# Decoder layer, 8 cores: the projection stage reordered for the first keys, and its value, cross-attention and output-weight parts made entries of the attention loop

### What does this kernel compute?

```python
x = _layernorm(x + attn(x))        # below
x = _layernorm(x + xattn(x, ctx))  # below
x = _layernorm(x + ffn(x))         # Hadamard, int8 activations, ternary weights, silu(gate) * up, down

# attn: 32 heads of 16; weights int4 by row, activations int4 by chunk (64 tokens) and channel group
result, ch_bias, n = _chunk_decompose(x)
proj = lambda w, wq, b: result @ wq + ch_bias @ w.T + b
Q = proj(q_weight, WQ, q_bias) * HEAD_DIM ** -0.5
K = proj(k_weight, WK, k_bias)
V = proj(v_weight, WV, v_bias)
ctx = einsum('bhqk,bkhd->bqhd', softmax(einsum('bqhd,bkhd->bhqk', Q, K)), V)
out = proj(_chunk_decompose(ctx), o_weight)

# xattn
query = ctx_1024 @ Wq.T + bq
key = ctx_1024 @ Wk.T + bk
attention = softmax(query @ key.T)
x_m = x @ attention.T
```

### What does the change do?

- Both raw weights (q, k) are loaded first, then the transposed ones; a row scale waits for its raw weight alone. The key scale is taken before the levels of x.
- The buffers of the row scale, of the bias split and of their banks are doubled, and the key's row is made before x is rounded.
- TensorE takes two of the four cross-attention energies before the first key projection and two behind it.
- The loop begins with the first keys. The value's bias, row and split, the last two row maxima of the energies and the cross-attention's reciprocal go between its first steps; the divisions go to ScalarE and the additions of the identity to GpSimd.
- The value products, the transposes of the cross-attention and the output weight's row become entries of `MISC_AT`; sums and roundings of the feed-forward weights move to later steps.
- The maxima of a group are written into a 128-column block for each query tile, two transposes put them at their rows, and VectorE adds them to the queries; the copy and the DMA are gone. AHEAD goes from 14 to 10.

```diff
-AHEAD, LAG = 14, 4
+AHEAD, LAG = 10, 4
...
-            MISC_AT = {8 * g - 5: ("nm", g) for g in range(NG)}
-            MISC_AT.update({-10: ("q", 1), -7: ("k", 1), 13: ("q", 2), 15: ("k", 2), 29: ("q", 3), 31: ("k", 3)})
-            MISC_AT.update({min(16 * ct + 21, STEPS + LAG + 1): ("ctx", ct) for ct in range(KD)})
-            MISC_AT.update({9: ("total", 0), 33: ("total", 1)})
-            MISC_AT.update({1: ("turned", 0), 5: ("turned", 1), 7: ("turned", 2), 17: ("turned", 3)})
-            READ_BY = {"nm": lambda i: ("nm_T", i + 1), "q": lambda i: ("y", 2 * i + 1), "k": lambda i: ("y", 2 * i + 2),
+            MISC_AT = {8 * g - 2: ("nm", g) for g in range(NG)}
+            MISC_AT.update({-1: ("q", 1), 0: ("k", 1), 13: ("q", 2), 15: ("k", 2), 29: ("q", 3), 31: ("k", 3)})
+            MISC_AT.update({min(16 * ct + 23, STEPS + LAG + 1): ("ctx", ct) for ct in range(KD)})
+            MISC_AT.update({1: ("v", 1), 3: ("v", 3), 4: ("attn", 0), 5: ("attn", 1), 7: ("attn", 2), 8: ("attn", 3)})
+            MISC_AT.update({9: ("turned", 0), 10: ("turned", 1), 11: ("turned", 2), 12: ("turned", 3)})
+            MISC_AT.update({16: ("rows", 3), 18: ("total", 0), 42: ("total", 1)})
+            READ_BY = {"nm": lambda i: ("nm_added", i + 1), "q": lambda i: ("y", 2 * i + 1), "k": lambda i: ("y", 2 * i + 2),
                        "ctx": lambda i: ("ctx", i + 1), "total": lambda i: ("ws", i + 1),
-                       "turned": lambda i: ("turned", i + 1)}
+                       "turned": lambda i: ("turned", i + 1), "attn": lambda i: ("attn_T", i + 1),
+                       "v": lambda i: ("v", i + 1), "rows": lambda i: ("row_out", 2)}
...
-            SUM_AT = dict(zip((-1, 0, 1, 2, 3, 4, 5, 6, 7, 9, 19, 21, 24, 26, 29, 31), range(LOOPED)))
+            SUM_AT = dict(zip((1, 3, 5, 7, 9, 11, 13, 15, 17, 20, 27, 29, 31, 33, 35, 37), range(LOOPED)))
             SUM_AT.update(zip((68, 69, 70, 71, 72, 73), range(LOOPED, LOOPED + 6)))
-            ROUND_AT = dict(zip((11, 13, 16, 18, 21, 23, 26, 28, 36, 39, 41, 44, 47, 50, 53, 56), range(LOOPED)))
-
-            W_V_AT, V_AT, ROWS_AT, W_O_AT = -9, -5, -3, 7
+            ROUND_AT = dict(zip((19, 21, 23, 25, 27, 29, 31, 33, 43, 45, 47, 49, 51, 53, 55, 57), range(LOOPED)))
+
+            W_V_AT, W_O_AT = 0, 24
...
             def dve_max(dve, m):
                 g, tile = divmod(m, 8)
                 j, qt = head_of(tile)
-                at = QT * j + qt
+                at = ROWS * j + HD * (1 - g % 2)
                 dve.wait_ge(E("s_mm"), m + 1)
-                dve.tensor_reduce(neg_max[:, g % 2, at:at + 1], s_bank[m % 3], AX.X, ALU.max, negate=True).then_inc(E("max"), 1)
+                if m == 0:
+                    dve.wait_ge(E("nm_clear"), 1)
+                if tile == 0 and g > 1:
+                    dve.wait_ge(E("nm_mm"), g - 1)
+                dve.tensor_reduce(neg_max[:, g % 2, qt, at:at + 1], s_bank[m % 3], AX.X, ALU.max, negate=True).then_inc(E("max"), 1)
 
             def pe_nm(pe, g):
                 pe.wait_ge(E("max"), 8 * g + 8)
-                pe.transpose(misc[0:GH * QT, 0:P], neg_max[:, g % 2, :], identf[:]).then_inc(E("nm_mm"), 1)
-
-            def dve_nm_T(dve, g):
+                for qt in range(QT):
+                    last = pe.transpose(misc[:, qt * P:(qt + 1) * P], neg_max[:, g % 2, qt, :], identf[:])
+                last.then_inc(E("nm_mm"), 1)
+
+            def dve_nm(dve, g):
+
+                q = heads_of["q"][g % 4]
                 dve.wait_ge(E("nm_mm"), g + 1)
-                if 16 * g > 0:
-                    dve.wait_ge(E("nm_in"), 16 * g)
-                dve.tensor_copy(nm_T[:], misc[0:GH * QT, 0:P]).then_inc(E("nm_T"), 1)
-
-            def sp_nm(sp, g):
-
-                sp.wait_ge(E("nm_T"), g + 1)
-                at = HD * (1 - g % 2)
-                sp.dma_start(heads_of["q"][g % 4][at:at + ROWS * (GH - 1) + 1:ROWS], nm_T[:]).then_inc(E("nm_in"), 16)
+                dve.tensor_tensor(q[:], q[:], misc[:, 0:TQ], ALU.add).then_inc(E("nm_added"), 1)
 
             def pe_scores_T(pe, n, a):
 
                 g, tile = divmod(n, 8)
                 j, part = head_of(tile)
                 if tile == 0 and a == 0:
-                    pe.wait_ge(E("nm_in"), 16 * (g + 1))
+                    pe.wait_ge(E("nm_added"), g + 1)
...
-            e_attn = early_room[:, 0:KD * S].rearrange("p (k t) -> p k t", k=KD)
+            e_attn = turned
...
-            ROW_BANK, BIAS_BANKS, E_BANK = psum[2], (psum[7], psum[1], psum[7]), psum[3:7]
-            QK_BANK, O_BANK, V_BANK = psum[0:2], psum[6], (psum[3], psum[4], psum[5], psum[3])
+            ROW_BANK, BIAS_BANKS, E_BANK = (psum[2], psum[6], psum[6], misc), (psum[7], psum[1], psum[7]), psum[3:7]
+            QK_BANK, V_BANK = psum[0:2], (psum[6], misc, psum[6], misc)
+
+            def act_divide(act, n):
+
+                act.wait_ge(E("e_rec"), 1)
+                act.activation(e_attn[:, n, :], e_attn[:, n, :], ACT.Copy, scale=e_rec[:, n:n + 1]).then_inc(E("e_divided"), 1)
+
+            def pool_own(pool, n):
+
+                own = e_attn[:, n, n * P:(n + 1) * P]
+                pool.wait_ge(E("e_divided"), n + 1)
+                pool.tensor_tensor(own, own, identf[:], ALU.add).then_inc(E("e_own"), 1)
+
+            def pe_attn(pe, n, bank):
+
+                pe.wait_ge(E("e_own"), KD)
+                for m in range(KD):
+                    last = pe.transpose(bank[:, m * P:(m + 1) * P], e_attn[:, m, n * P:(n + 1) * P], identf[:])
+                last.then_inc(E("attn_mm"), 1)
+
+            def act_attn(act, n, bank):
+                act.wait_ge(E("attn_mm"), n + 1)
+                act.copy(attn_T[:, n, :], bank).then_inc(E("attn_T"), 1)
...
-                    load_w("q")
+                    load_raw("q")
+                    load_raw("k")
+                    load_turned("q")
                     for i, w in enumerate("qkv"):
                         sp.dma_start(b_row[32 * i:32 * i + 1, :], io[w + "b"]).then_inc(E("b_in"), 16)
-                    load_w("k")
+                    load_turned("k")
                     for i, name in enumerate(("xWq", "xWk")):
                         sp.dma_start(xw[:, i], io[name].rearrange("(k p) d -> p k d", p=P)).then_inc(E("xw_in"), 16)
                     for i, name in enumerate(("xbq", "xbk")):
                         sp.dma_start(xb[:, i:i + 1], io[name]).then_inc(E("xw_in"), 16)
                     sp.dma_start(feat, io["ctxT"].rearrange("(k p) t -> p k t", p=P)).then_inc(E("xw_in"), 16)
-                    load_w("v")
-                    for p in range(RING - 2):
-                        sp_piece(sp, p)
+                    load_raw("v")
+                    load_turned("v")
...
                     pool_weight_scaled(pool, 2)
-                    pool_mix(pool, 1)
                     pool_split_rest(pool, 2, CB)
                     pool_split_low(pool, 2, CB)
+                    for n in range(KD):
+                        pool_own(pool, n)
+                    pool_mix(pool, 1)
                     pool_mix(pool, 2)
...
+                    pe_rows(pe, 1, sbc, ROW_BANK[1])
                     pe_bias(pe, 0, x_dec, wT["q"], b_row, BIAS_BANKS[0])
                     pe_bias(pe, 1, x_dec, wT["k"], b_row, BIAS_BANKS[1])
-                    pe_rows(pe, 1, sbc, ROW_BANK)
-
                     pe.wait_ge(E("xw_in"), 16 * 5)
                     for n in range(2):
                         for k in range(2):
                             last = pe.matmul(E_BANK[n], xw[:, n, k, :], feat[:, k, :], start=k == 0, stop=k == 1)
                         last.then_inc(E("xqk_mm"), 1)
+
+                    def energies(ns):
+                        for n in ns:
+                            pe.matmul(E_BANK[n], xqk[:, 0, n * P:(n + 1) * P], xqk[:, 1, :], start=True, stop=True).then_inc(E("e_mm"), 1)
+
                     pe_qk(pe, 0, 0, QK_BANK[0])
                     pe.wait_ge(E("xqk"), 2)
-                    for n in range(KD):
-                        pe.matmul(E_BANK[n], xqk[:, 0, n * P:(n + 1) * P], xqk[:, 1, :], start=True, stop=True).then_inc(E("e_mm"), 1)
+                    energies((0, 1))
+                    pe.wait_ge(E("split0"), 2)
                     pe_qk(pe, 0, 1, QK_BANK[1])
-                    pe_bias(pe, 2, x_dec, wT["v"], b_row, BIAS_BANKS[2])
-                    pe_rows(pe, 2, sbc, ROW_BANK)
-
-                    pe.wait_ge(E("e_own"), KD)
-                    for n in range(KD):
-                        for m in range(KD):
-                            last = pe.transpose(E_BANK[n][:, m * P:(m + 1) * P], e_attn[:, m, n * P:(n + 1) * P], identf[:])
-                        last.then_inc(E("attn_mm"), 1)
-
+                    energies((2,))
+                    pe.wait_ge(E("row_done"), 2)
+                    pe.wait_ge(E("w_scaled"), 2)
+                    energies((3,))
                     pe.wait_ge(E("y"), 2)
...
-                    pe.wait_ge(E("row_done"), 3)
```

(165 more changed lines are left out.)

36 lines of the change are left out of this document (15 added, 21 removed).

### What did one profiled run look like?

One profiled execution on the slowest core, in us unless ns is written; L12 is line 12 of the kernel. 1 busy time (PEld: TensorE's weight loads), 2 busy tenths in 40 slices (PEclk: granted clock), 3 DMA queues, 4 the chain that ended last, 5 costly groups with the idle time before them and its releaser, 6 DMA issues. The chain is left out here.

```text
span 258.1 us, 3544 instructions; the slowest of 8 cores (254.2 to 258.1 us)
## 1 busy us (share of the span) xinstructions
PE 207.0 (80%) x1272; PEld 113.8 (44%) x1272; DVE 171.6 (67%) x330; ACT 127.8 (50%) x239; POOL 87.7 (34%) x86
## 2 busy tenths in 40 slices
PE   0006996943899989998899899975989799999971
PEld 0002122313333546555345455544545588849640
DVE  1845998669882644878977885827685554518873
ACT  0003446261613599777676355579723698601520
POOL 5260034136781420596543566400001950000000
PEclk9999996795756998999899999997599999999998
DMA  6899999910004020045440245150000003330011
GB/s 132 292 306 306 321 341 276 297 40 0 1 6 159 1 80 4 13 152 170 159 150 18 81 168 189 54 165 0 0 0 3 1 2 109 98 121 3 0 41 41
DMA packets 14007, 27.74 MB, mean 107 GB/s; under 512 B 1635, under 2 KB 5155, under 8 KB 13990
## 3 DMA queue, kind: packets, MB, share of 16 engines
q1 hardware_dynamic: 13990, 27.51, 33.5%
HBM read 24.86 MB, written 0.52 MB: 98 GB/s over the span
## 5 line engine op out<-in xcount | busy, mean ns | idle before, releaser
L458 DVE TENSOR_REDUCE neg_max<-banks 128x1 f32<-128x512 f32 x64 | 41.9, 682 | 14.5 <-PE banks L450 14.4
L497 ACT ACTIVATE probs<-banks 128x512 f32<-128x512 f32 x64 | 35.9, 597 | 26.1 <-PE banks L485 26.1
L450 PE MATMUL banks<-k_heads,q_heads 32*128 32x512 f32 x128 | 44.7, 709 | 2.7 <-DVE neg_max L458 2.5
L485 PE MATMUL banks<-q_heads,k_heads 32*128 32x256 f32 x256 | 39.7, 413 | 0.2 <-ACT probs L497 0.2
L571 POOL TENSOR_SCALAR f_raw<-f_raw,f_rec 128x1024 f32<-128x1024 f32 x24 | 27.1, 1138 | 13.6 <-DVE f_rec L566 13.6
L485 PEld LDWEIGHTS banks<-q_heads,k_heads 32*128 32x128 f32 x256 | 24.5, 191 | 5.1 <-issue 2.0
L548 ACT ACTIVATE f_dump<-f_raw 128x1024 bf16<-128x1024 f32 x24 | 25.4, 1061 | 0.3 <-PEq L683 0.3
L584 POOL TENSOR_SCALAR f_int_all<-f_raw 128x1024 bf16<-128x1024 f32 x16 | 16.7, 1044 | 20.9 <-DVE f_raw L577 20.9
L510 PE MATMUL banks<-probs,v_st 128*32 128x256 f32 x256 | 20.8, 400 | 1.6 <-ACT probs L497 0.8
L450 PEld LDWEIGHTS banks<-k_heads,q_heads 32*128 32x128 f32 x128 | 12.9, 200 | 15.2 <-DVE neg_max L458 8.0
L1056 POOL TENSOR_TENSOR rstd<-vare,half 128x1 f32<-128x1 f32 x2 | 1.1, 548 | 44.0 <-DVE vare L1317 44.0
(11 more groups left out here) (238 smaller groups left out, 410.1 us busy)
## 6 DMA issues: line engine op xcount, KB each, us to landing
f_raw<-in_ffn_dram SPq DMA_DIRECT2D x24, 512.0 KB, 4.2
f_raw<-hy SPq DMA_DIRECT2D x16, 128.0 KB
f_int_all<-in_xT_dram SPq DMA_DIRECT2D x4, 256.0 KB, 5.2
f_int_all<-in_q_dram SPq DMA_DIRECT2D x1, 1024.0 KB, 9.3
f_int_all<-in_qT_dram SPq DMA_DIRECT2D x1, 1024.0 KB, 12.2
f_int_all<-in_k_dram SPq DMA_DIRECT2D x1, 1024.0 KB, 13.1
f_int_all<-in_kT_dram SPq DMA_DIRECT2D x1, 1024.0 KB, 16.2
f_raw<-in_v_dram SPq DMA_DIRECT2D x1, 1024.0 KB, 11.1
```

The lines of the kernel that those rows point to most:

```text
L450: pe.matmul(s_bank[m % 3], heads_of["q"][g % 4][row_tile(j), qt * P:(qt + 1) * P], heads_of["k"][g % 4][row_tile(j), :], start=True, stop= ...
L458: dve.tensor_reduce(neg_max[:, g % 2, at:at + 1], s_bank[m % 3], AX.X, ALU.max, negate=True).then_inc(E("max"), 1)
L485: return pe.matmul(st_bank[n % 3][:, a * TQ:(a + 1) * TQ], heads_of["k"][g % 4][row_tile(j), kt * P:(kt + 1) * P], heads_of["q"][g % 4][ro ...
L497: act.activation(probs[:, 2 * part:2 * part + 2, j, :], st_bank[n % 3].rearrange("p (a t) -> p a t", t=TQ), ACT.Exp).then_inc(E("exp"), 1)
```

### How fast was the old version?

| what | value |
|---|---|
| time, median of 3 runs | 260.27 us |
| the profiled execution | 260.01 us, span of its slowest core 258.1 us |
| spans of the 8 cores | 254.2 to 258.1 us |
| busy | PE 207.0, DVE 171.6, ACT 127.8, POOL 87.7 us |
| granted TensorE clock, core 3 | 0.911 mean; 1.00 in 30 to 40 us, 0.66 in 40 to 50, 0.67 in 60 to 70, 0.50 in 70 to 80 |
| TensorE busy | 8.57 of 20 to 30 us, 4.79 of 50 to 60, 6.74 of 60 to 70, 18.90 of 100 to 120 |

### Did it help?

Run time went up by 1.5%.

The changed kernel is slower: the ratio of its time to that of the kernel before is 1.0154 with a 95% interval of 1.0109 to 1.0199, about 264 us against 260.2.

The account below looks back on a forecast made before the run. The prediction held that nothing but a chain of handovers bounds the kernel where the change acts. It summed -26 us before the loop and +16 us in it to -10, so 250 us, likeliest 249.8, range 243 to 256.

Parts of the forecast that it names:

- What stands ahead of the loop: Before the self-attention loop: first keys near 42 us, first scores near 45, first exponential near 64, 26 us earlier.
- The work that the loop takes over: In the self-attention loop: moved work added in whole because TensorE was nearly full there, 16 us more.
- value products: In the loop on TensorE: the moved value products add 5.5 us at full clock.
- transposes: In the loop on TensorE: the moved transposes add 3.4 us.
- larger maxima: In the loop: maxima handled as 256 instead of 128 columns add 2 us.
- turns on one bank: In the loop: turns on the one shared bank add 3 us.
- clock: TensorE again idles before the loop and starts at 0.5 of its clock, adding some 2 us.
- that is 16 us on 80: The loop's sum: products, transposes, maxima, bank turns and clock add 16 us to its 80 us.
- The strongest way to slower: In the loop: eight maxima additions and twelve bank turns each stall TensorE over 1.3 us; near 262 us; slower 0.07.

### Why was the prediction wrong?

The forecast was 249.8 us (243 to 256): 26 us gained ahead of the loop, 16 us more in it.

**The main cause.** In the loop GpSimd multiplies the output weight by its scales and rounds 16 pieces of the feed-forward weights; VectorE clips each rounded piece, and GpSimd then converts it. The changed kernel takes 1.54% more (interval 1.09 to 1.99%) because GpSimd's pieces come into the new loop late and close together, ahead of the row maxima that TensorE needs: VectorE awaits them in program order, and its clips take twice as long beside them. With GpSimd's product of the output weight cut to a quarter the kernel took 257.5 us instead of 264. With its 16 roundings cut to a quarter as well it took 254.2 us, while the same cut left the kernel before at 260.75 us (one run). So some 10 us of the new order hang on GpSimd, where the old order shows no cost. The work itself is not new: in the old order GpSimd had ended the product at 91.9 us, 12.4 us before the first rounding could start; in the new one the product starts at 103.3 us, one step ahead of that rounding, and the divisor is ready at 104.5 us. Here is GpSimd of the kernel before, with its idle time ahead of the first rounding:

```profile
87.43 4.51 POOL L681 TENSOR_TENSOR f_int_all<-f_int_all,xb_T 128x2048 f32<-128x2048 f32 x1 [8.56 <-ACT xb_T L674]
104.36 2.21 POOL L571 TENSOR_SCALAR f_raw<-f_raw,f_rec 128x1024 f32<-128x1024 f32 x2 [12.41 <-DVE f_rec L566]
```

**What stands ahead of the loop: right in kind, 2 to 3 us too early.** The first scores were forecast near 45 us and came at 46.5, the first keys near 42 us and came at 44.8 (VectorE waited 2.36 us for their product behind two energies), the first exponential near 64 us and came at 66.5. The gain at the start of the loop was 23.3 us where 26 were said.

**The work that the loop takes over: near in size, in part by luck.** Value products, transposes, larger maxima, turns on one bank and clock were put at 16 us. Between steps 0 and 20, where most of them stand, the lead shrank by 11.7 us. With GpSimd's work cut in both orders, the stretch from the first exponential to the last pair is 95.5 us in the new order and 80.9 in the old, 14.6 us more. On TensorE the value products took 6.3 us (5.5 forecast), the transposes 2.6 (3.4 forecast) and the maxima's transposes 1.7 us more than before (2 forecast). But 2.9 us of those 11.7 are a wait that no term named, for VectorE's rounding of the value weight.

**The step that failed** is the size of what the loop takes over, "that is 16 us on 80": the stretch from the first exponential to the last pair grew from 79.3 to 105.4 us, by 26.1. The sum added TensorE's own work and took the order of the other engines' pieces, the moved roundings and the output weight's product, as free: they stand in no term. Two stretches behind step 20 came to 14.1 us, and with GpSimd's work cut to a quarter 9.9 us of the whole 26.1 were gone:

- Steps 20 to 32, 9.0 us. VectorE stood 3.84 us at the first clip, TensorE then waited 2.26 us and ran its next matmuls at half clock up to 115.7 us. With the product cut to a quarter 5.8 of these 9.0 us came back. With the clip only moved two steps back, and nothing taken away, the kernel ended 3.7 us earlier, at a ratio of 1.0012 (0.996 to 1.0063). Of these 9.0 us the clock is a good part: in one execution of the changed kernel the granted clock from 107 to 130 us was 0.85 on two cores (3 and 5) and 0.70 on the slowest, core 6, and steps 20 to 32 took 25.3 and 25.4 us on those two, 26.8 to 27.8 on the other six.
- Steps 44 to 62, 5.1 us (17.7 before, 22.7 after). A rounding stands in every second step where it had stood in every third, a rounding and its conversion take GpSimd 2.55 us, and two steps cannot be much shorter while VectorE awaits them. VectorE waits little here (1.4 us); it is filled, busy for 20.0 of the 22.7 us, since a clip beside GpSimd takes 1.4 us where one alone takes 0.7. With the roundings cut to a quarter 3.1 of the 5.1 us came back. The other 2 us are, by its rows, TensorE's own: it has 16 score products for the maxima in this stretch where it had 8, for the shorter lead moves them later, and with GpSimd lightened it was busy for the whole stretch. With the later lists alone in the kernel before, the stretch took 19.7 us. Here is GpSimd of the changed kernel in that stretch:

```profile
154.99 1.54 POOL L566 TENSOR_SCALAR f_raw<-f_raw,f_rec 128x1024 f32<-128x1024 f32 x1
156.50 1.04 POOL L579 TENSOR_SCALAR f_int_all<-f_raw 128x1024 bf16<-128x1024 f32 x1
157.52 1.54 POOL L566 TENSOR_SCALAR f_raw<-f_raw,f_rec 128x1024 f32<-128x1024 f32 x1
159.04 1.04 POOL L579 TENSOR_SCALAR f_int_all<-f_raw 128x1024 bf16<-128x1024 f32 x1
```

and VectorE beside it, where each pair of maxima stands behind a clip:

```profile
156.66 1.42 DVE L572 TENSOR_SCALAR f_raw<-f_raw 128x1024 f32<-128x1024 f32 x1
158.01 1.27 DVE L460 TENSOR_REDUCE neg_max<-banks 128x1 f32<-128x512 f32 x2
159.20 1.43 DVE L572 TENSOR_SCALAR f_raw<-f_raw 128x1024 f32<-128x1024 f32 x1
```

The sum closes: -23.3 at the start, +26.1 in the loop, +1.1 for the transposed output weight (awaited 2.04 us instead of 0.96, since its load follows the last conversion) are +3.9; the spans differ by 4.0 us. This is the slowest core of each; on the other cores of the changed kernel the loop took 103.9 to 106.2 us, and from the last pair to the end it was 88.6 to 89.2 us (88.4 to 89.0 before).

**The strongest way to slower: near in its size, by luck, and wrong in its cause.** It named stalls by the additions of the maxima, two steps ahead of their use, and by the turns on one bank, over 1.3 us each, 262 us. The new form of the maxima, put alone into the kernel before at its old steps, took 259.8 and 260.6 us there, no difference, and in the changed kernel TensorE waited 1.5 us in all for the additions. The turns cost waits of 0.2 to 0.6 us each. The long stall came from the clips. It held the clock down, as that passage said of its own stalls.

**Left open.** With GpSimd lightened in both orders 6.6 us of gain remain where 10 were said: the first exponential came 21.5 us earlier instead of 26, and the loop took 14.6 us more instead of 16. The lead of 10 steps was not tried by itself. The cut of the roundings takes away both the waiting for them and the longer clips, and no run separates these two, nor, to the microsecond, TensorE's waiting from the half clock that went with it.

### What carries over to other kernels?

When work is moved into a software-pipelined loop, lay out the program order of every engine by steps, that of the idlest too: GpSimd was busy 36% of the span and held the loop. An instruction that awaits a slow engine should not stand directly ahead of one that the critical engine needs; let it follow some steps behind its producer, which alone gave 1.4% here. Compare the time that a slow engine needs for a piece with the length of the steps that the list gives it.

### What did the runs show of the hardware?

A rounding on GpSimd took 1.12 us by itself and 1.54 to 1.56 us where VectorE's clip ran against it; the clip took 0.68 us alone and 1.42 us there. On average the clip went from 796 to 1049 ns and the rounding from 1138 to 1305 ns (L577 and L571 before), these lines of the page after:

```profile
L566 POOL TENSOR_SCALAR f_raw<-f_raw,f_rec 128x1024 f32<-128x1024 f32 x24 | 31.1, 1305 | 11.2 <-DVE f_rec L561 11.2
L572 DVE TENSOR_SCALAR f_raw<-f_raw 128x1024 f32<-128x1024 f32 x16 | 16.8, 1049 | 5.8 <-POOL f_raw L566 5.8
```

The clip that starts at 156.66 us ends at 158.08, 0.54 us behind the end of the conversion at 157.54, which is 0.14 us less than its length alone. The Trainium skill, "SBUF — State Buffer", section "Who interferes with whom", says that VectorE in a two-port mode and GpSimd hold one pair of ports in turn, each for a whole instruction. By that rule the later of two overlapping rows lasts for the other's remainder plus its own time; the trace agrees but for the 0.14 us.

In the changed kernel a wait of 2.26 us on TensorE, from 108.0 us, was followed by over 5 us at a granted clock of 0.50: pairs of score products took 1.21 and 1.06 us, and again 0.70 and 0.59 from 115.73 us. The Trainium skill, "TensorE: Matmul & The Clock Gate", section "What's actually happening", says that the array has just two clocks and gets the lower one when it has not been busy; these rows agree, with their ratio of 1.7 to 1.8.

A wait of such a length does not always bring the clock down. With the clip moved two steps back, TensorE waited 2.55 us, and the granted clock of the slowest core stayed at 1.00 from 109 to 120 us:

```profile
112.59 1.13 PE L519 MATMUL banks<-pv_sb,gather 128*128 128x256 f32 x4 [2.55 <-DVE q_heads L472]
113.65 0.70 PE L448 MATMUL banks<-k_heads,q_heads 32*128 32x512 f32 x2
```

On six of the other seven cores of that execution the same wait, 2.5 us, was followed by a stretch at half clock. So in this loop a short wait of the critical engine can be paid a second time, and cores with the same program differ in it.
